# Moving id loads, a store wait and one copy in a recommendation-tower kernel

### What is the reference?

```python
e = jnp.stack([tbl_0[ids[:, 0]], ..., tbl_38[ids[:, 38]]], axis=1)   # (2048, 39, 16)
x0 = xk = e
direct = []
for idx, (W, b) in enumerate([(w0, b0), (w1, b1), (w2, b2)]):
    z = relu(jnp.einsum('bhd,bkd,hks->bsd', x0, xk, W) + b[None, :, None])
    if idx != 2:
        xk = z[:, :64, :]; direct.append(z[:, 64:, :])
    else:
        direct.append(z)
z = jnp.sum(jnp.concatenate(direct, axis=1), axis=-1)                # (2048, 256)
h = jnp.concatenate([z, dense_ctx], axis=1)
h = jnp.maximum(h @ W_top1 + b_top1, 0.0)
h = jnp.maximum(h @ W_top2 + b_top2, 0.0)
y = h @ W_top3                                                       # (2048, 1)
```

### Which lines change?

Ids of odd blocks are loaded at step 4 of a turn for the second half of that turn, and those of even blocks at step 8 for the next turn (before: at steps 6 and 2); the first such load moves ahead of the loop, and the ids get 128 more rows of zeros that the last load of the loop reads. ScalarE's wait for the stored results leaves the end of the turn and stands ahead of the next write of the result buffer. Layer 0's last tile, which is loaded as four copies of 64 KB, gets three in all but the first chunk; the matmul that reads its low part takes 96 rows.

```diff
-            sp.dma_start(ids_sb[:, 1, :], ids[ROWS:2 * ROWS, :]).then_inc(ids_loaded[1], 16)
+            for b in (1, 2):
+                sp.dma_start(ids_sb[:, b % 2, :], ids[b * ROWS:(b + 1) * ROWS, :]).then_inc(ids_loaded[b % 2], 16)
...
-                for r in range(4):
+
+                for r in range(4 if section is FIRST and rel == 0 else 3):
                     sp.dma_start(shifts[32 * r:32 * (r + 1), SHORT_0, :],
                                  fields_from(c, 48, (1, 4), (1, 8))).then_inc(last_loaded, 16)
...
             def step_loads(section, j, rel):
-                if section is LOOP and rel % PER_BLOCK == 2:
-
-                    r = rel // PER_BLOCK % 2
-                    load_ids(2 * j + 2 + r, r, gathered_in(r, j + 1))
+                if section is LOOP and rel == 4:
+                    load_ids(2 * j + 3, 1, gathered_in(1, j + 1))
+                if section is LOOP and rel == 8:
+
+                    load_ids(2 * j + 4, 0, gathered_in(0, j + 2))
...
-                                dve.wait_ge(last_loaded, 80 * (c + 1))
+                                dve.wait_ge(last_loaded, 64 * (c + 1) + 16)
...
             def store_y(t):
                 act.wait_ge(top3_done, t + 1)
+
+                act.wait_ge(y_stored, 16 * (t + 1))
                 nc.scalar.copy(y_sb, top_c).then_inc(y_ready, 1)
...
             take_first_turned(0)
+
+            act.sem_inc(y_stored, 16)
...
                 section_scalar(LOOP, j)
-                act.wait_ge(y_stored, 16 * (j + 1))
...
-            act.wait_ge(y_stored, 16 * (LOOPS + 1))
+            act.wait_ge(y_stored, 16 * (LOOPS + 2))
...
-        "ids": a["ids"],
+        "ids": np.concatenate([a["ids"], np.zeros((ROWS, FIELDS), a["ids"].dtype)]),
```

### What did one profiled run look like?

The page is one execution under the profiler, slowest core; times in us unless marked ns, Lnnn a source line. Parts: engine busy times, 40 slices in busy tenths (PEclk is TensorE's granted clock), DMA queues, the critical chain, the costliest instruction groups (busy, mean ns, idle before and its releaser), DMA issues.

```text
span 2546.5 us, 31591 instructions
## 1 busy us (share of the span) xinstructions
PE 2432.9 (96%) x7748; PEld 1445.1 (57%) x7748; DVE 2124.7 (83%) x1994; ACT 1192.2 (47%) x1422; POOL 1932.9 (76%) x1208
## 2 busy tenths in 40 slices
PE   3899999999999999999999999999999999999998
PEld 1356555555555555555555556655566555566564
DVE  3689887898978988799887898888897888878993
ACT  1155454454444455445454554454544554444552
POOL 7588886887868878688877888878886887865652
PEclk9899999999999999999999999999999999999998
DMA  7889997988979989788887888969988789879980
GB/s 203 207 213 212 207 213 165 219 209 202 224 168 214 222 205 213 179 209 207 219 209 182 211 210 205 223 161 223 220 207 192 194 214 208 208 175 223 213 188 0
DMA packets 295893, 507.69 MB, mean 199 GB/s; under 512 B 39371, under 2 KB 57195, under 8 KB 295419
## 3 DMA queue, kind: packets, MB, share of 16 engines
q1 hardware_dynamic: 275659, 500.06, 82.0%
q0 software_dynamic: 20000, 5.16, 1.8%
q10 hardware_dynamic: 16, 0.01, 0.0%
HBM read 496.83 MB, written 8.27 MB: 198 GB/s over the span
## 4 chain that ended last, share of the span: by engine, by line
PE 40%; POOL 24%; issue 16%; DMA 7%; SPq 7%; DVE 4%; ACT 1%; POOLq 0%; DVEq 0%; ACTq 0%
PE acc L813 21%; POOL prod_lo L467 15%; POOL emb L450 9%; PE acc L837 6%; PE acc L823 5%; PE acc L821 5%; DVE prod L599 3%; DMA ids_sb<-ids 3%; DMA x_dram<-h 2%; DMA x_rep<-x_dram 2%; SPq L386 2%; SPq L383 1%; SPq L373 1%; SPq L369 1%; ACT prod_hi L697 1%
## 5 line engine op out<-in xcount | busy, mean ns | idle before, releaser
L467 POOL TENSOR_TENSOR prod_lo<-prod,prod_hi 128x1024 fp32r<-128x1024 f32 x562 | 1331.6, 2384 | 416.0 <-ACT prod_hi L697 409.6
L599 DVE TENSOR_TENSOR prod<-x,x_rep 128x1024 f32<-128x1024 f32 x1152 | 1336.8, 1216 | 171.6 <-PE acc L837 82.1
L813 PE MATMUL acc<-prod,w_whole 128*128 128x512 f32 x2944 | 1404.1, 597 | 1.4 <-DVE prod L599 0.9
L697 ACT CAST prod_hi<-prod 128x1024 fp32r<-128x1024 f32 x562 | 589.1, 1048 | 559.6 <-DVE prod L599 423.5
L813 PEld LDWEIGHTS acc<-prod,w_whole 128*128 128x128 f32 x2944 | 558.9, 191 | 426.3 <-issue 349.4
L837 PE MATMUL acc<-prod_lo,w_hi 128*128 128x512 f32 x1316 | 637.8, 554 | 40.5 <-POOL prod_lo L467 40.2
L450 POOL DMA_INDIRECT emb<-table,ids_sb x585 | 556.8, 952 | 137.9 <-issue 117.3
L821 PE MATMUL acc<-prod_hi,w_hi 128*128 128x512 f32 x1316 | 591.1, 449 | 30.0 <-ACT prod_hi L697 29.2
L823 PE MATMUL acc<-prod_hi,w_lo 128*128 128x512 f32 x1316 | 521.7, 396 | 0.0
L837 PEld LDWEIGHTS acc<-prod_lo,w_hi 128*128 128x128 f32 x1316 | 244.9, 189 | 298.5 <-issue 211.6
L821 PEld LDWEIGHTS acc<-prod_hi,w_hi 128*128 128x128 f32 x1316 | 248.0, 188 | 147.9 <-issue 58.2
(11 more groups left out here) (46 smaller groups left out, 647.3 us busy)
## 6 DMA issues: line engine op xcount, KB each, us to landing
x_rep<-x_dram SPq DMA_DIRECT2D x576, 512.0 KB, 12.1
shifts<-x_dram SPq DMA_DIRECT2D x384, 256.0 KB, 3.7
x_rep<-x_dram SPq DMA_DIRECT2D x64, 384.0 KB, 10.3
own_last_sb<-x_dram SPq DMA_DIRECT2D x64, 256.0 KB
shifts<-x_dram SPq DMA_DIRECT2D x256, 64.0 KB
own_sb<-x_dram SPq DMA_DIRECT2D x64, 256.0 KB, 4.0
emb<-table,ids_sb POOLq DMA_INDIRECT x585
x_rep<-x_dram SPq DMA_DIRECT2D x64, 128.0 KB, 11.4
```

The source lines that it names most:

```text
L467: nc.gpsimd.tensor_tensor(prod_lo[:, p:p + 2, :], prod[:, p:p + 2, :], prod_hi[:, hi:hi + 2, :].bitcast(f32), ALU.subtract).then_inc(pool_ ...
L599: nc.vector.tensor_tensor(to, x.unsqueeze(1).to_broadcast([128, n, COLS]), operand, ALU.mult).then_inc(prod_ready, 1)
L697: nc.scalar.copy(prod_hi[:, hi:hi + 2, :], src).then_inc(hi_ready, 1)
L813: last = nc.tensor.matmul(z, w_whole[:, k, :], prod[:, ring + i, :], start=first and i == 0, stop=final and i == len(g.tiles) - 1)
```

### How long did it take before?

| | before |
|---|---|
| median of 3 runs | 2545.12 us |
| profiled execution: its time, its span | 2548.28 us, 2546.5 us |
| TensorE (PE) busy | 2432.9 us (96%) |
| VectorE (DVE) busy | 2124.7 us (83%) |
| GpSimd (POOL) busy | 1932.9 us (76%) |
| ScalarE (ACT) busy | 1192.2 us (47%) |
| mean granted TensorE clock | 0.987 |
| DMA moved | 507.69 MB, 199 GB/s |
| chain that ended last | PE 40%, POOL 24%, issue 16%, DMA 7%, SPq 7%, DVE 4% |

### Faster or slower?

The kernel after takes 2505.08 us (median of 6 runs, 2495.72 to 2512.15) against 2543.32 us for the kernel before (6 runs, 2540.64 to 2548.52). One execution of the kernel before, among those that the later kernels are timed beside, took 6256.73 us and is left out of the ratios as a slow one.

What follows compares the result with a forecast made beforehand. TensorE, busy 96% of the span, was taken to bound the loop. Terms of 12 + 3 + 2 = 17 us, less some returning as other TensorE waits, gave 2530 us, 8 times in 10 between 2519 and 2542.

Steps and rivals of the forecast that it cites:

- I had counted 2: VectorE's waits for x_rep loads issued behind the fourth copy: 2 us counted as gain from leaving the copy out.
- are mostly hidden behind TensorE: VectorE's 79.9 us of waits for x_rep loads: claimed mostly hidden, so only 2 us counted.
- the 33.4 us of the matmul rows: TensorE in the loop: claimed to wait openly for little more than GpSimd's low parts, 33.4 us in 26 waits.
- The two costs of the copy, an issue and 64 KB: Fourth copy: costs SyncE one issue and the DMA engines 64 KB in each of 63 chunks, 4 MB of 507.69.
- 12 us, 1.7 us at each of 7 turn ends: Turn ends: putting off the stored-y wait moves cast, low part and TensorE up about 1.7 us, 7 times, 12 us.
- does nothing: Turn end: ScalarE claimed idle from storing y at 741.41 to the cast at 745.63; about 1.73 us read as store wait.
- TensorE's stop of 1.68 us: Turn end: TensorE idles 1.68 us at 756.98 for a low part, behind the delayed cast; claimed to move up about 1.7 us.
- The ids were forecast at 3 us: GpSimd's id waits: earlier loads remove most of 6.6 us, of which perhaps 3 us lie on the path.
- 12 + 3 = 15 us: Store wait put off at 7 turn ends, 12 us, plus earlier id loads, 3 us; the copy's 2 us come on top.
- some of it returns as other waits: Whole change: some taken off the 17 us sum for what returns as other waits of TensorE, giving 2530 us.
- the way to the other side that I named: Loop: x_rep loads end last, delayed by moved id loads; some us lost, about 2551 us; chance of slower 0.04.

### Why the forecast of 15 us became 38 us

**The main cause: leaving out the fourth copy gave 32 of the 38 us, and I had counted 2.** With three copies alone in place of four, the kernel took 2513.12 us beside 2545.36 us (ratio 0.9859, interval 0.9831 to 0.9888). The step that failed was the sentence that VectorE's waits of 79.9 us for the x_rep loads (rows of x0 for layers 1 and 2, issued by SyncE behind these copies) "are mostly hidden behind TensorE". They are not. In a chunk of the kernel before, a wait of 3.67 us of VectorE went on to ScalarE's cast, GpSimd's low part and three stops of TensorE. Leaving out the copy alone took VectorE's wait from 79.9 to 61.2 us and the waits of TensorE's weight loads from 102.6 to 73.9 us, 28.7 us less. Some 7 of the 32 us can have come through TensorE's clock (an estimate, see the ids below), which no longer fell in that run either.

**How much TensorE waited was read from the wrong rows.** I took the 33.4 us of the matmul rows as nearly all there was to win. From 400 to 2480 us, the same stretch, TensorE's weight loads waited 102.6 us for other engines before and 48.7 us after. Half a microsecond in each of 63 chunks, 32 us, was there to be won, although TensorE was 96% busy by the page.

**The two costs of the copy, an issue and 64 KB, were named, but not sized.** With the 64 KB still moved, but issued by ScalarE, the kernel took 2531.39 us; with the issue kept and the copy cut to 2 KB it took 2529.42 us; beside both the kernel before took 2543.67 us. So the place on SyncE's list counts: taking the copy off it gave 12.3 us. What the bytes cost is not shown, because the 2 KB copy also took SyncE's queue for only 354 ns in place of a median of 656 ns. The Trainium skill, "DMA: Bandwidth & Descriptors", section "Issuing engines are not separate DMA queues", states that DMAs started by several engines run on the same 16 DMA engines and that another issuer saves only the sequencer's time. The run with ScalarE as the issuer fits this: it won 12.3 of 32.2 us. By the Trainium skill that time is usually small beside the DMA itself; here it was 0.66 us beside the 12.1 us (median) from issue to landing of an x_rep load, and its move still gave 12.3 us over 62 copies.

**The wait for the stored results: the mechanism was right, its size was not.** I forecast 12 us, 1.7 us at each of 7 turn ends; with this wait moved alone the kernel won 4.6 us (0.9956 to 0.9991). I took the whole gap ahead of ScalarE's cast, 1.73 us, for the wait. After the change 0.75 to 1.12 us of it stay at the six ends where the loop goes on, while at the seventh, where it is left, the gap is 0.03 us before and 0.04 us after. So most of what stays belongs to going round the loop, and the wait was only about 0.8 us; six times 0.8 is 4.8 us. The reading that ScalarE "does nothing" from the store to the cast was wrong too: it made two copies, until 742.87, and if the store landed within the 2.23 us that it took at most at the seventh end, the wait was over at 743.64, before the product was ready at 743.90. That going round the loop holds ScalarE up by fetching instructions was not measured. The Trainium skill, "Runtime: NRT & Kernel Launch", section "Instruction fetch mechanics", states that a taken branch to code outside the window held in the engine's instruction memory must wait for a fetch. The idle time that only the six ends show agrees with it, but no run here tells this from another cost of the branch.

**GpSimd's line at the turn's end did not get shorter.** I counted TensorE's stop of 1.68 us at this place among what can be won. It is 1.66 us after: from GpSimd's first low part to the end of the stop it takes 9.31 us before and 9.33 after, with three gathers in between in both.

**The ids were forecast at 3 us and gave 6.3 us alone** (0.9959 to 0.999). The wait of GpSimd was on the path, as I said, but what it cost stood in no term: a fall of TensorE's clock. Behind each of the five waits for ids in the kernel before TensorE stopped for 1.84 to 2.28 us, the granted clock went to its lower level (0.50), and four matmuls took 2.88 to 3.56 us in place of 1.88, 6.7 us more in all. With the loads of ids moved alone none of these falls is left, while TensorE's weight loads wait no less (109.4 us against 102.6). That the 6.3 us are near the 6.6 us that GpSimd waited is chance by this reading. The shortest of the five stops (1.84 us) and a stop at the same place with the ids moved, which no fall followed (1.81 us), are nearly as long, so what tips the clock stays open. Ids and store wait together gave 10.0 us, where I had counted 12 + 3 = 15 us for the two.

**That some of it returns as other waits was right for those two parts and wrong for the whole.** With store wait and ids both moved and four copies kept, VectorE's waits for x_rep rose from 79.9 to 100.9 us. With three copies they fell, to 52.3 us in the kernel after. The rise is the way to the other side that I named, the x_rep loads as what ends last; it cost less than was won, and leaving out the copy removed it.

### What carries over to other kernels?

Read the waits of a 96% busy TensorE from its weight loads too: of one wait the weight load's row showed 1.81 us here and the matmul's 0.99. Then look at the granted clock behind its longest stops, since a stop of 2 us was followed by matmuls at about half speed. A wait of an engine that has slack is hidden only if no stop of TensorE follows it in the timeline, so follow one such wait through to its end before you write it off. When a small load is dropped from a list that one queue works in order, price it by all that stands behind it, times the number of chunks, and not by its bytes alone.

### What did the runs show that was not expected?

The store of y, 1 KB, had landed within 2.23 us while the x_rep loads needed a median of 12.1 us; ScalarE's wait for it was therefore short. Going round the loop left a gap of 0.75 to 1.12 us between a product and ScalarE's first cast of it. A load of ids that came 0.75 to 1.91 us late was followed, each time, by a fall of TensorE's clock 8 to 10 us later. And a copy of 64 KB, 4 MB of 507.69 MB (0.8%) in all, cost 1.4% of the time.
